# Last bias rows on GpSimd, VectorE's last divisions earlier, other shares of the last scaling, and more products of zeros

## The diff under test

GpSimd takes over the split of the second bias and of the column sums (`split_bias`, fifteen operations in the last round); VectorE keeps a copy of the sums and the making of `parts_bf` (`copy_sums`, in the round before). The part of `extremes` that needs the means becomes `from_mean` and, for the last round but one, comes behind the last two divisions. Unit 6 is scaled by ScalarE instead of VectorE, unit 9 by GpSimd instead of ScalarE, and VectorE scales its three units before it finishes any. TensorE gets five products of zeros behind the GELU operation before the last, and four instead of two behind the first bias products. The declarations of the new buffers and semaphores are left out.

```diff
-    H_SCALER = ("dve", "dve", "act", "dve", "act", "pool", "dve", "act", "act", "act")
+    H_SCALER = ("dve", "dve", "act", "dve", "act", "pool", "act", "act", "act", "pool")
...
                 if i == NH - 1:
-                    pe.wait_ge(b2_step, 2)
+                    pe.wait_ge(sums_copied, 1)
...
@@ -558,11 +559,14 @@
 
             pe.wait_ge(h_ready, 14)
             warm(7, 1)
+            pe.wait_ge(h_ready, len(UP) - 1)
+            warm(5, 1)
             pe.wait_ge(h_ready, len(UP))
-            pe.wait_ge(b2_step, 12)
+            pe.wait_ge(parts_made, 1)
+            pe.wait_ge(b2_step, 15)
             for u in range(4):
                 add_b2(u)
-            warm(2, 7)
+            warm(4, 7)
             pe.wait_ge(hmax_ready, 1)
             spread(hmax1, 7, hmax_rows)
             for u in range(4, 7):
@@ -786,10 +790,42 @@
...
+            def split_bias():
+
+                b2, first = b2_bc[0:5, :], id_sb[0:5, 0:5]
+                pool.wait_ge(late_loaded, 16)
+                pool.wait_ge(sums_copied, 1)
+                nc.gpsimd.tensor_scalar(b2_hi[:, :], b2, 1.0, 0.0, ALU.mult, ALU.add).then_inc(b2_step, 1)
+                nc.gpsimd.tensor_scalar(sum_hi[:, :], w2_sums[:, :], 1.0, 0.0, ALU.mult, ALU.add).then_inc(b2_step, 1)
+                pool.wait_ge(b2_step, 1)
+                nc.gpsimd.tensor_tensor(b2_rest[:, :], b2, b2_hi[:, :], ALU.subtract).then_inc(b2_step, 1)
+                pool.wait_ge(b2_step, 2)
+                nc.gpsimd.tensor_tensor(sum_low[:, :], w2_sums[:, :], sum_hi[:, :], ALU.subtract).then_inc(b2_step, 1)
+                pool.wait_ge(b2_step, 3)
+                nc.gpsimd.tensor_scalar(b2_mid[:, :], b2_rest[:, :], 1.0, 0.0, ALU.mult, ALU.add).then_inc(b2_step, 1)
+                nc.gpsimd.tensor_scalar(placed[0][:, :], b2_hi[:, :], first[:, 0:1], 0.0, ALU.mult, ALU.add).then_inc(b2_step, 1)
+                pool.wait_ge(b2_step, 5)
+                nc.gpsimd.tensor_tensor(b2_low[:, :], b2_rest[:, :], b2_mid[:, :], ALU.subtract).then_inc(b2_step, 1)
+                nc.gpsimd.tensor_scalar(placed[1][:, :], b2_mid[:, :], first[:, 1:2], 0.0, ALU.mult, ALU.add).then_inc(b2_step, 1)
+                nc.gpsimd.tensor_scalar(placed[3][:, :], sum_hi[:, :], first[:, 3:4], 0.0, ALU.mult, ALU.add).then_inc(b2_step, 1)
+                nc.gpsimd.tensor_scalar(placed[4][:, :], sum_low[:, :], first[:, 4:5], 0.0, ALU.mult, ALU.add).then_inc(b2_step, 1)
+                pool.wait_ge(b2_step, 7)
+                nc.gpsimd.tensor_scalar(placed[2][:, :], b2_low[:, :], first[:, 2:3], 0.0, ALU.mult, ALU.add).then_inc(b2_step, 1)
+                pool.wait_ge(b2_step, 8)
+                nc.gpsimd.tensor_tensor(both_1[:, :], placed[0][:, :], placed[1][:, :], ALU.add).then_inc(b2_step, 1)
+                pool.wait_ge(b2_step, 10)
+                nc.gpsimd.tensor_tensor(both_2[:, :], placed[3][:, :], placed[4][:, :], ALU.add).then_inc(b2_step, 1)
+                pool.wait_ge(b2_step, 12)
+                nc.gpsimd.tensor_tensor(both_3[:, :], both_1[:, :], placed[2][:, :], ALU.add).then_inc(b2_step, 1)
+                pool.wait_ge(b2_step, 14)
+                nc.gpsimd.tensor_tensor(b2_rows[:, :], both_3[:, :], both_2[:, :], ALU.add).then_inc(b2_step, 1)
+
             for i in range(NH):
                 n, c = roped_in(i)
                 if c < NCH:
                     rope(n, c)
+                if i == NH - 1:
+                    split_bias()
...
-            def split_b2():
-
-                b2, first, sums = b2_bc[0:5, :], id_sb[0:5, 0:5], bank[5][0:5, 0:P]
+            def copy_sums():
                 dve.wait_ge(sums_psum, 1)
-                nc.vector.tensor_copy(sum_hi[:, :], sums).then_inc(b2_step, 1)
...
-                nc.vector.tensor_tensor(sum_low[:, :], sums, sum_hi[:, :], ALU.subtract).then_inc(b2_step, 1)
-                nc.vector.tensor_copy(b2_hi[:, :], b2).then_inc(b2_step, 1)
...
-                nc.vector.scalar_tensor_tensor(out=b2_rows[:, :], in0=sum_low[:, :], scalar=first[:, 4:5], in1=b2_four[:, :],
-                                               op0=ALU.mult, op1=ALU.add).then_inc(b2_step, 1)
+                nc.vector.tensor_copy(w2_sums[:, :], bank[5][0:5, 0:P]).then_inc(sums_copied, 1)
+                nc.vector.tensor_scalar(parts_bf[:, :], id_sb[0:5, :], 0.0, param("parts")[0:5, :], ALU.mult,
+                                        ALU.add).then_inc(parts_made, 1)
...
                 if i == NH - 2:
-                    split_b2()
+                    copy_sums()
 
             def extremes(i):
-                cols, n = slice(2 * (i - NH + 2), 2 * (i - NH + 3)), 5 * (i - NH + 2)
+                cols = slice(2 * (i - NH + 2), 2 * (i - NH + 3))
                 both = res[:, 2 * i:2 * i + 2, :]
-                mean = mv2[:, 2 * i:2 * i + 2, 0]
                 nc.vector.tensor_reduce(highest[:, cols], both, X, ALU.max).then_inc(extremes_found, 1)
                 nc.vector.tensor_reduce(lowest[:, cols], both, X, ALU.min).then_inc(extremes_found, 1)
+
+            def from_mean(i):
+                cols, n = slice(2 * (i - NH + 2), 2 * (i - NH + 3)), 5 * (i - NH + 2)
+                mean = mv2[:, 2 * i:2 * i + 2, 0]
                 dve.wait_ge(stats2_ready, 2 * i + 2)
                 dve.wait_ge(extremes_found, n + 2)
                 nc.vector.tensor_tensor(above[:, cols], highest[:, cols], mean, ALU.subtract).then_inc(extremes_found, 1)
@@ -1071,6 +1088,7 @@
             extremes(NH - 2)
             divide_last(0, 6)
             divide_last(1, 0)
+            from_mean(NH - 2)
             largest_x(NH - 3)
             largest_of(NH - 2)
             residual_last(0, 7)
@@ -1078,6 +1096,7 @@
             moments_last(0)
             moments_last(1)
             extremes(NH - 1)
+            from_mean(NH - 1)
             largest_of(NH - 1)
 
             dve.wait_ge(scale_step, NH)
@@ -1132,14 +1151,9 @@
             dve.wait_ge(h_scaled, 1)
             scale_h(0)
             scale_h(1)
+            scale_h(3)
             dve.wait_ge(h_step, 2)
-            finish(0)
-            scale_h(3)
-            finish(1)
-            finish(2)
-            finish(3)
-            scale_h(6)
-            for u in range(4, len(UNITS)):
+            for u in range(len(UNITS)):
                 finish(u)
```

More of the change, by code:

```diff
@@ L91, in build @@
         b2_hi, b2_mid, sum_hi = sb("b2_hi", [5, P], BF16), sb("b2_mid", [5, P], BF16), sb("sum_hi", [5, P], BF16)
-        b2_rest, b2_low, b2_first, b2_both, b2_three, b2_four, sum_low = (
-            sb(f"b2_{n}", [5, P]) for n in ("rest", "low", "first", "both", "three", "four", "sum_low"))
+        b2_rest, b2_low, sum_low, w2_sums, both_1, both_2, both_3 = (
+            sb(f"b2_{n}", [5, P]) for n in ("rest", "low", "sum_low", "w2_sums", "both_1", "both_2", "both_3"))
+        placed = [sb(f"placed{r}", [5, P]) for r in range(5)]
         b2_rows, parts_bf = sb("b2_rows", [5, P], BF16), sb("parts_bf", [5, P], BF16)
@@ L152, in build @@
         bias_psum, bvbc_ready, att_bias_ready = sem("bias_psum"), sem("bvbc_ready"), sem("att_bias_ready")
-        wmax_ready, wmax_rows, wq_step, weights_quantized, sums_psum, b2_step = (
+        wmax_ready, wmax_rows, wq_step, weights_quantized, sums_psum, b2_step, sums_copied, parts_made = (
             sem("wmax_ready"), sem("wmax_rows"), sem("wq_step"), sem("weights_quantized"),
-            sem("sums_psum"), sem("b2_step"))
+            sem("sums_psum"), sem("b2_step"), sem("sums_copied"), sem("parts_made"))
         raw_stats1, stats1_ready, eps1_added, rstd1_ready = (
@@ L936, in quantize_weights @@
                                         ALU.add).then_inc(weights_quantized, 1)
-            def split_b2():
-                b2, first, sums = b2_bc[0:5, :], id_sb[0:5, 0:5], bank[5][0:5, 0:P]
+            def copy_sums():
                 dve.wait_ge(sums_psum, 1)
-                nc.vector.tensor_copy(sum_hi[:, :], sums).then_inc(b2_step, 1)
-                dve.wait_ge(b2_step, 1)
-                nc.vector.tensor_tensor(sum_low[:, :], sums, sum_hi[:, :], ALU.subtract).then_inc(b2_step, 1)
-                nc.vector.tensor_copy(b2_hi[:, :], b2).then_inc(b2_step, 1)
[L946 to L954, removed]
-                                               op0=ALU.mult, op1=ALU.add).then_inc(b2_step, 1)
[L956 to L962, removed]
-                nc.vector.scalar_tensor_tensor(out=b2_rows[:, :], in0=sum_low[:, :], scalar=first[:, 4:5], in1=b2_four[:, :],
-                                               op0=ALU.mult, op1=ALU.add).then_inc(b2_step, 1)
```

## What the kernel has to compute

```python
x = x + xattn(layernorm(x), ctx, ctx)        # 16 heads of 8, rotary positions, softmax
x = x + ffn(layernorm(x))
...
def quant(x):
    scale = max(max(abs(x)), 1e-6) / 127.0   # one scale for the whole tensor
    return round(x / scale), scale
def qlinear(x, w, b):
    xq, sx = quant(x); wq, sw = quant(w)
    return (xq @ wq.T + b) * (sw * sx)
h = gelu(qlinear(ln, w1, b1))                # 128 -> 512
o = qlinear(h, w2, b2)                       # 512 -> 128
```

## The kernel as it stood

| what | value |
|---|---|
| median of 3 runs | 186.97 us |
| profiled execution, its own time | 186.54 us |
| its span in the profile | 184.8 us |
| PE, PEld busy | 161.3 us (87%), 110.9 us (60%) |
| DVE busy | 162.0 us (88%) |
| ACT busy | 125.9 us (68%) |
| POOL busy | 98.1 us (53%) |

### One profiled run, no edit

The page is one execution under the profiler, slowest core; times in us unless marked ns, Lnnn a source line. Parts: engine busy times, 40 slices in busy tenths (PEclk is TensorE's granted clock), DMA queues, the critical chain, the costliest instruction groups (busy, mean ns, idle before and its releaser), DMA issues.

```text
span 184.8 us, 8301 instructions
## 1 busy us (share of the span) xinstructions
PE 161.3 (87%) x3507; PEld 110.9 (60%) x3507; DVE 162.0 (88%) x417; ACT 125.9 (68%) x192; POOL 98.1 (53%) x158
## 2 busy tenths in 40 slices
PE   7687999998998999999899999999978785566993
PEld 2244676785866767678576777777746421112792
DVE  5899895989889898898987889999997869997994
ACT  8468778295676848748668574773635699992980
POOL 3272796675856865876686376532305269000900
PEclk9999999999999999999999999999999999997599
DMA  5702233222231212312131101010000000000047
GB/s 188 253 0 82 74 108 82 95 63 67 67 106 46 76 60 63 114 46 75 60 132 60 47 19 60 5 64 4 4 0 5 0 0 0 4 0 0 28 161 268
DMA packets 6997, 11.95 MB, mean 65 GB/s; under 512 B 1392, under 2 KB 1904, under 8 KB 6960
## 3 DMA queue, kind: packets, MB, share of 16 engines
q1 hardware_dynamic: 6960, 11.42, 18.4%
HBM read 5.51 MB, written 2.10 MB: 41 GB/s over the span
## 4 chain that ended last, share of the span: by engine, by line
PE 47%; DVE 35%; issue 8%; ACT 6%; DMA 1%; POOL 1%; DVEq 0%; ACTq 0%
DVE hmax L1104 9%; DVE nmx L877 9%; PE banks L349 8%; PE banks L336 7%; PE banks L384 6%; PE banks L297 5%; PE banks L582 4%; PE banks L316 3%; PE banks L396 3%; PE banks L402 3%; ACT hidden L665 2%; PE banks L370 2%; DVE stats L834 2%; DMA res<-in_x 1%; PE banks L555 1%
## 5 line engine op out<-in xcount | busy, mean ns | idle before, releaser
L877 DVE TENSOR_REDUCE nmx<-banks 128x16 f32<-128x1024 f32 x32 | 37.7, 1218 | 6.2 <-PE banks L336 6.2
L665 ACT ACTIVATE hidden<-banks 128x1024 f32<-128x1024 f32 x32 | 31.0, 1021 | 10.9 <-PE banks L370 10.9
L384 PEld LDWEIGHTS banks<-v_blk,hidden 128*64 128x64 f32 x960 | 29.2, 138 | 5.8 <-issue 5.8
L384 PE MATMUL banks<-v_blk,hidden 128*64 128x18 f32 x960 | 30.7, 212 | 0.0
L349 PE MATMUL banks<-hidden,rows_k 32*64 32x128 f32 x1024 | 22.7, 280 | 3.5 <-DVE nmx L877 2.3
L349 PEld LDWEIGHTS banks<-hidden,rows_k 32*64 32x64 f32 x1024 | 15.3, 131 | 7.5 <-issue 5.8
L336 PE MATMUL banks<-hidden,rows_q 32*64 32x256 f32 x512 | 18.0, 386 | 1.9 <-DVE rows_q L860 1.2
L1104 DVE TENSOR_REDUCE hmax<-hidden 128x1 f32<-128x1024 f32 (+1 forms) x17 | 18.4, 1148 | 1.0 <-ACT hidden L697 1.0
L661 ACT ACTIVATE mT<-banks 128x128 bf16<-128x128 f32 x16 | 4.4, 277 | 20.1 <-PE banks L362 20.1
L697 ACT ACTIVATE hidden<-banks,b1s,s 128x1024 f32<-128x1024 f32 (+1 forms) x17 | 18.0, 1188 | 0.2
L757 POOL TENSOR_TENSOR by_sink<-turnedk,early_sb 128x512 f32<-128x512 f32 x8 | 10.2, 1275 | 10.6 <-ACT turnedk L599 10.6
(11 more groups left out here) (151 smaller groups left out, 351.3 us busy)
## 6 DMA issues: line engine op xcount, KB each, us to landing
res<-in_x SPq DMA_DIRECT2D x8, 256.0 KB, 3.0
hidden<-in_ctxT SPq DMA_DIRECT2D x8, 256.0 KB, 3.7
hidden<-rows_q SPq DMA_DIRECT2D x30, 64.0 KB, 2.1
hidden<-rows_k SPq DMA_DIRECT2D x28, 64.0 KB, 1.9
out<-res SPq DMA_DIRECT2D x6, 256.0 KB, 2.3
late_sb<-in_late SPq DMA_DIRECT2D x1, 578.0 KB, 3.6
out<-res SPq DMA_DIRECT2D x4, 128.0 KB, 1.9
mid_sb<-in_mid SPq DMA_DIRECT2D x1, 385.0 KB, 5.6
```

Source lines behind the costliest of these rows:

```text
L384: mm = nc.tensor.matmul(bank[6][e * SEQ:(e + 1) * SEQ, (t * PAIRS + j) * VC:(t * PAIRS + j + 1) * VC], probs[i % 2][:, j // 2, j % 2, t, e ...
L665: nc.scalar.activation(probs[i % 2][:, g:g + 2, :, :, :, :].rearrange("p g s t e q -> p (g s t e q)"), scores[:, g:g + 2, :].rearrange("p ...
L877: nc.vector.tensor_reduce(nmx[i % 2][:, g:g + 2, :].rearrange("p g x -> p (g x)"), scores[:, g:g + 2, :].rearrange("p g (x k) -> p (g x) k ...
```

## A guess before measuring

VectorE was taken to hold the chain in the last attention round, splitting the bias before the last row maxima. Gains of 0.8 (split), 0.3 (divisions) and 0.4 (tail) sum to 1.5 us: 186.97 to 185.5 us, range 184.4 to 186.6.

## Timing with the edit

| kernel | median | executions | range |
|---|---|---|---|
| before | 187.25 us | 4 | 186.57 to 187.93 |
| after | 185.07 us | 4 | 183.7 to 185.83 |

What follows compares the result with a forecast made beforehand.

Steps and rivals of the forecast that it cites:

- the two terms in attention: Last round of attention: 0.8 us from taking the bias split off VectorE, 0.3 us from starting the last divisions earlier.
- the term of the end: Whole tail after the hidden maximum: 0.4 us gained, last products ending near 181.4 instead of 181.54, with better spread stores.
- The split on GpSimd: Last row maxima: VectorE, freed of the split's small operations, waits for scores; 0.8 us gained, no new wait on GpSimd.
- The divisions: Last divisions start 0.5 us earlier; three operations then stand before the last residual, which keeps about 0.3 us.
- The clock: TensorE before the last maximum: nine products of zeros hold 2.4 GHz; spreading, 0.79 us, shrinks by about 0.3 us.
- The new shares: Last scaling: ScalarE takes nine blocks instead of eight, 8.34 us becoming about 9.4 us, ending near 180.4.
- The way to a slower kernel that was feared: Clock falls anyway, zeros delay spreading 0.9 us, ScalarE ends 1 us later: 187.8 us; chance of over 1% slower 0.07.

## Looking back

### Why the forecast held, and where it missed

The forecast was 185.5 us, 1.5 us less than the 186.97 us known then, in a range of 184.4 to 186.6; measured were 185.07 us, and by the ratio of the means 2.3 us less than before. The sign and the sizes of the two terms in attention held; the term of the end was too small by more than half.

**The main cause.** The largest single part of the 1.2% is that VectorE no longer splits the bias in front of the last row maxima, since GpSimd does it: the maxima start 7.70 us behind those of the round before instead of 8.46. With the split alone put back on VectorE it was 8.46 us again, and the kernel took 186.51 us, 1.2 us (0.6 to 1.7) more than three other variants that keep the split on GpSimd took on the same chip. The last divisions gave 0.24 us more in the traces. The parts in attention alone gave 1.4 us, those at the end alone (the products of zeros, the new shares of the last scaling and its order) 1.0 us (0.3 to 1.6), and together 2.3 us. What made the gain at the end is shown only in traces: with the zeros TensorE's clock falls for a shorter time or not at all, but taking back the zeros alone, or the new shares alone, cost nothing that the times could show (ratio 0.986 and 0.985, against 0.988 for the whole change).

**The split on GpSimd, forecast 0.8 us.** It was read from one pair of rows: the scores were there at 132.44 and the maxima began at 133.33. The split held VectorE for 3.07 us there (130.26 to 133.33), and the copies that stay take 0.47, so 2.6 us were taken away. That all but 0.8 of it was slack came out: 0.76 us measured, with 1.81 us of VectorE waiting afterwards. GpSimd had the 5.5 us that its fifteen operations need. One two-input operation on 5x128 took it 0.42 us, and VectorE 0.27. The Trainium skill, "GPSIMD Engine Reference", section "Engine selection", has GpSimd some two times slower than VectorE for operations with two inputs; by that rule, the trace agrees in kind (a factor of 1.6 at this size). The slower engine was still the right one, since it had nothing to do. Not foreseen was that the shorter wait also keeps TensorE busy: with the split back on VectorE one traced execution had the clock at half for 3.4 us from 136.0 us on, and lost 1.3 us there. The kernel before had a mean clock of 0.973 or less in 7 of its 20 counted executions on one chip and in 1 of 15 on another, the parts in attention alone in none of 10. That those are such falls was not traced.

**The divisions, forecast 0.3 us.** Three small operations on the means were put behind the two last divisions instead of in front of them. With the old order alone put back the residual that follows them started 0.24 us later behind the products with the values (3.77 against 3.53 us). The kernel took 185.60 us then, a difference that its time can't resolve (ratio 0.988 in both). The size was right and the reason given for it wrong: the three operations were said to stand in front of the residual and take back 0.2 of 0.5 us. They stand in a wait for TensorE and cost nothing; it is the second division that gains only 0.25 us, since it has to wait for its products. Another 0.35 us between the traces before and after in this place are for the most part a gap of 0.27 us that vanished also with the old order, and whose cause stays open.

**The end, forecast 0.4 us.** This is the step that missed: from the maximum over all hidden values to the end of the span it is 0.97 us less between the two traces, and the parts at the end alone gave 1.0 us (0.3 to 1.6) in the kernel before. The forecast had the last products of the net end at 181.4 instead of 181.54 us, 0.14 us sooner, and so left 0.26 us for the stores. Measured up to the end of the last products were 0.45 us. Here a term was dropped. The forecast let ScalarE's scaling end near 180.4, which is the old start of 171.09 plus 9.4 us, so the 0.3 us that the spreading saved (0.30 measured) was not taken off its start. With it taken off, with the 9.19 us that the scaling took, and with the 1.12 us from its end to that of the last products (178.04 to 179.16 after), they end 0.44 us sooner. Behind the last products it was 0.52 us, where the forecast had 0.26: 0.15 in the last finishes and 0.37 in the stores. Before, the DMA engines were full (share 1.07, 410 GB/s) when the last finish ended, and in the kernel after they were nearly empty then (0.06). But how long the stores take behind the last finish differs between traces by as much as this gain: 2.22 to 2.73 us in five with the new shares, 2.59 to 2.95 in three with the old. So the 0.37 us is what one pair of traces has, and not a settled worth of the new shares.

**The clock, forecast to stay at 2.4 GHz.** It did in the traced execution, but only in two of four of this kernel. In the other two its mean was 0.991, that is a fall of some 3.4 us. Among the kernels with the split on GpSimd, those with nine products of zeros had a mean of 1.00 in 6 of 16 executions and 0.991 in the other 10; those with two had 1.00 in none of 16, and the long fall, 0.98, in 15. With the split on VectorE nine products of zeros gave 1.00 in 3 of 19. With the old order of the divisions alone put back, the traced execution had the clock at half from 171.0 to 174.4 us. TensorE had just waited twice for VectorE's first scalings (0.59 and 0.48 us), while the gap that the zeros fill was filled. The way to a slower kernel that was feared, a fall under the zeros that delays the spreading by 0.9 us, showed in none of the five traces with nine products of zeros: the spreading took 0.49 us in each. So the zeros take away the long fall, and a short one still comes in the products of the first units. Why in some executions and not in others was not found: the two waits are as long in the trace of the kernel after, where the clock held. The Trainium skill, "TensorE: Matmul & The Clock Gate", section "What's actually happening", has a clock gate with two states, 1.2 and 2.4 GHz, set by how busy the array has been; by that rule, the traces agree: every stretch shows 0.50, 1.00 or a mean of the two, and every fall comes behind a stretch in which TensorE waited.

**The new shares (unit 6 to ScalarE, unit 9 to GpSimd), forecast to lengthen ScalarE's list from 8.34 to 9.4 us.** It became 9.19 us, and ScalarE bounds the end now: the chain that ended last runs over it. The last part of that chain:

```profile
168.85 2.10 ACT hidden L719
170.95 1.99 ACTq L62
172.94 3.98 ACT hidden L719 x2
...
176.96 1.08 PE banks L586 x16
```

(start us, us, what; ACTq is ScalarE's sequencer, and its 1.99 us stand where the second scaling runs.)

With the old shares put back and the new zeros kept the kernel is as fast (ratio 0.985 with an interval of 0.981 to 0.989, against 0.988): in its trace the last finish comes 0.42 us sooner than with the new shares, and the span ends 0.55 us later behind it, for a trickle of last packets that kernels with the new shares show as well. With the old zeros and the new attention, new shares gave 0.9863 and old ones 0.9923, on two chips, whose intervals just touch. That points to either part at the end bringing most of what both bring, but it is not shown, and how the 1.0 us divides between them is not settled.

### What to carry to other kernels

Work taken from the engine that holds the chain is worth the distance to the next input that it would have to wait for, and that is read from two rows: 0.8 of 2.6 us here. When a stage ahead gets shorter, its saving has to be taken off the start of everything behind it, or the sum loses it. At the end of a kernel, look behind the last result, at whether the DMA engines are full or empty when it is written; but the time that the stores took behind it differed by 0.5 us between traces of nearly the same code, so one pair of traces doesn't price it. Products of zeros that fill only the longest wait of TensorE left short falls here, and one trace without a fall does not show that the clock is held: the granted clock of all timed executions has to be looked at.

### What the runs showed of the hardware

- In three kernels a wait of 1.6 us without any product (166.06 to 167.66 in the kernel before) was followed by 6.8 to 7.0 us at half clock in the trace, and the mean clock of nearly all their executions fits a fall of that length. The fall began 2.3 us after the start of the wait in one trace and 4.1 and 4.7 us after it in the others. A fall of the same length cost 1.2 us more where it began later, since it then lay on the products and not on the small operations ahead of them (12.35 against 11.16 us from `inv_h` to the last finish, with the same shares).
- A short fall, 3.4 us, also came behind waits of 0.5 to 0.8 us, in some executions and not in others: with the same 0.69 of 1.5 us of busy time ahead, the clock fell at 136.0 us in one trace and stayed full in another.
- In the kernel after, the executions with a short fall took 185.18 and 185.83 us, those without one 183.7 and 184.97; with the shares as before 185.09 to 185.60 against 184.44 to 185.13.
- The stores ran at about full share, 355 to 410 GB/s in most half microseconds, for 1.4 to 1.7 us behind the last finish, and the span ended some 0.7 to 0.9 us after the last packet.
